# Routing and tile tables moved to VectorE, the three-part split of k and q moved into PSUM

### Which function is being tuned?

```python
x = L0_attn_x                                   # 8 sequences x 512 tokens x 128, float32
# attention, 16 heads of 8, random Fourier features (no softmax)
q, k, v = x @ Wq.T + bq, x @ Wk.T + bk, x @ Wv.T + bv
p = einsum('blhd,dm->blhm', q, proj_mat) / sqrt(8)        # the same for k
q_prime = concatenate([cos(p), sin(p)], -1) / sqrt(128)
kv  = einsum('blhm,blhd->bhmd', k_prime, v)
out = einsum('blhm,bhmd->blhd', q_prime, kv).reshape(B, L, 128) @ Wo.T + bo
x = layernorm(x + out)
# 8 experts of 128 -> 512 -> 128, the two largest logits of each token
route_w = softmax(x @ Wr + br); mask = one_hot(top_k(route_w, 2)).sum(-2)
routed = route_w * mask; routed = routed / routed.sum(-1, keepdims=True)
h = relu(einsum('bsd,edh->ebsh', x, W1) + b1)
x = layernorm(x + einsum('bse,ebsd->bsd', routed, einsum('ebsh,ehd->ebsd', h, W2) + b2))
```

### What was edited?

- GpSimd no longer splits k and q. ScalarE evicts the projection to a bf16 part, TensorE subtracts that part in PSUM (a product with minus the identity in bf16), ScalarE evicts the next part, and so on: three evictions and two subtractions a side, in place of two evictions on ScalarE and three operations on GpSimd. The factor TURN goes into the weights. Sequence 0 keeps the old split, on VectorE.
- The choice of experts, its one-hot masks, the labels of the rows and the slots of the picks go from GpSimd to VectorE, with fewer operations.
- Both tables of tiles are made on VectorE with one tile per partition; TensorE spreads the columns over the partitions.
- GpSimd takes nine squares of a sequence instead of seven, and starts the eight sends in unit 15 together.
- kv's first step goes from unit 4 to 5, the logits from unit 9 to 10.
- In the expert tiles the row numbers have two sets of buffers, so VectorE waits for the sends of a round earlier; ScalarE reads each tile's expert singly instead of eight at a time.

```diff
-KV_STEP = [4, 5, 6, 7, 8, 9, 10, 11]
-KV_LAST = [5, 5, 6, 7, 8, 9, 10, 11]
-N_WLOADS = 12
+KV_STEP = [5, 5, 6, 7, 8, 9, 10, 11]
+N_WLOADS = 13
 N_SETUP = 8
-POOL_SQ = (1, 3, 4, 6, 8, 10, 12)
+POOL_SQ = (2, 3, 4, 6, 7, 8, 10, 11, 12)
...
+            def part_off(b, side, i):
+                pe.wait_ge(s["neg_ok"], 1)
+                wait(pe, "kq"[side] + "_ev", 3, b, i - 1)
+                pe.matmul(misc[:, side, :], negb[:, :], parts[:, side, i, :], start=False, stop=True,
+                          skip_group_check=True).then_inc(s["kq"[side] + "_off"], 1)
...
+            def table_turn(k, n, o, *free):
+                pe.wait_ge(s["cols_ok"], k + 1)
+                if free:
+                    wait(pe, *free)
+                for i, col in enumerate((e_col, row_col)):
+                    mm = pe.matmul(o[:, P + i * P:P + i * P + n], col[0:n, :].broadcast_to([n, P]), ident[0:n, 0:n],
+                                   start=True, stop=True, skip_group_check=True)
+                mm.then_inc(s["cols_mm"], 1)
...
-                    for step in (k for k, at in enumerate(KV_LAST if last else KV_STEP) if at == u):
-                        kv_product(b, step, *(("raw_ev", 1, b, 3) if first else ("bp_ev", 1, 0, 2) if last
-                                                             else ("xT_ev", 1, b, 2)))
+                    for step in (k for k, at in enumerate(KV_STEP) if at == u):
+                        kv_product(b, step, *(("bp_ev", 1, 0, 2) if last else ("k_ev", 3, b, 4)))
                     if u == 4 and not first:
                         wo_product(b - 1)
+                    if u == 2 and not last:
+                        project(0, 0, b + 1, "xT_ev", 1, b, 2)
+                    if u in (3, 4) and not last:
+                        part_off(b + 1, 0, u - 3)
                     if u == 6 and not last:
-                        project(0, 1, b + 1, *(("v_ev", 1, b, 1) if first else ("y_ok", 1, b, 0)))
-                    if u == 7 and not last:
-                        project(1, 1, b + 1, "k_ev", 1, b, 2)
-                    if u == 8 and not first:
-                        rows_T(b - 1, *(("b2_ok", 1, 0, 2) if last else ("q_ev", 1, b, 2)))
+                        project(1, 1, b + 1, *(("raw_ev", 1, b, 3) if first else ("y_ok", 1, b, 0)))
+                    if u in (7, 8) and not last:
+                        part_off(b + 1, 1, u - 7)
                     if u == 9 and not first:
+                        rows_T(b - 1, *(("b2_ok", 1, 0, 2) if last else ("q_ev", 3, b, 4)))
+                    if last and u == 10:
+                        table_turn(0, EARLY_TILES, misc[:, 1, :], "xr_ev", 1, b, 0)
+                    if u == 10 and not first:
                         logits(b - 1, "xr_ev", 1, b, 0)
                     if u == 12:
                         kv_turn(b)
+                    if u == 13:
+                        out_product(b, 0, 0, *(("q_ev", 3, b, 4) if first else ("lg_ok", 1, b, 0)))
+                        out_product(b, 0, 1)
                         if not first:
-                            ranks(b - 1, "lg_ok", 1, b, 0)
-                    if u == 13:
-                        out_product(b, 0, 0, *(("q_ev", 1, b, 2) if first else ("based", 1, b, 0)))
-                        out_product(b, 0, 1)
+                            ranks(b - 1, "kv_ev", 1, b, 1)
                     if u == 14:
...
-            def proj_evac(b, side, bank):
-                wait(act, "kq"[side] + "_mm", 1, b, 1)
-                wait(act, "split", 6, b, 3 * side - 3)
-                wait(act, "parts_out", 32, b, 16 * side - 16)
-                act.activation(parts[:, side, 0, :], misc[:, bank, :], ACT.Identity,
-                               bias=bqk_t[:, side:side + 1], scale=TURN)
+            def proj_evac(side, bank):
+                act.wait_ge(s["kq"[side] + "_mm"], 1)
+                act.activation(parts[:, side, 0, :], misc[:, bank, :], ACT.Identity, bias=bqk_t[:, side:side + 1])
                 act.activation(qk_f[:, side, :], misc[:, bank, :], ACT.Identity,
-                               bias=bqk_t[:, side:side + 1], scale=TURN).then_inc(s["kq"[side] + "_ev"], 1)
...
+            def part_evac(b, side, i):
+                if i == 0:
+                    wait(act, "kq"[side] + "_mm", 1, b, 1)
+                    wait(act, "parts_out", 32, b, 16 * side - 16)
+                    if b == 1:
+                        wait(act, "split", 3, side, 3)
+                else:
+                    wait(act, "kq"[side] + "_off", 2, b, i - 2)
+                act.activation(parts[:, side, i, :], misc[:, side, :], ACT.Identity, bias=bqk_t[:, side:side + 1])\
+                    .then_inc(s["kq"[side] + "_ev"], 1)
...
-                    if u in (6, 7) and not last:
-                        proj_evac(b + 1, u - 6, 1)
-                    if u == 8 and not first:
+                    if u in (2, 3, 4) and not last:
+                        part_evac(b + 1, 0, u - 2)
+                    if u in (6, 7, 8) and not last:
+                        part_evac(b + 1, 1, u - 6)
+                    if u == 9 and not first:
...
-            now_e = [first_e]
             def steps(n, i, r):
-                if n and r == 0 and n < RUN:
-                    if n == EARLY_TILES:
-                        act.wait_ge(s["tab_ok"], 4)
-                    now_e[0] = entries(mybir.EngineType.Activation, tab_e, i, EXP - 1)
                 if n == 1:
                     out_evac(BATCH - 1)
-                if n == 8:
+                if n == 10:
                     normalize(BATCH - 1)
-                if n == 12:
+                if n == 14:
                     rows_evac(BATCH - 1)
                 if n < RUN:
-                    weights(i, r, now_e[0][r])
+                    weights(i, r, of_tile[n])
                 if 1 <= n <= RUN:
                     scale_input(*back(i, r, 1))
+                if n + 1 < RUN:
+                    if n + 1 == EARLY_TILES:
+                        act.wait_ge(s["tab_ok"], 4)
+                    of_tile.append(entry(mybir.EngineType.Activation, n + 1))
...
+            def chosen(b):
+                hold(dve, "idx_ok", 1, b, 1)
+                for k in range(TOPK):
+                    ins = dve.tensor_tensor(hot[:, k, :, :], over(iota[:, :].unsqueeze(1), tile8),
+                                            over(idx8[:, :, k:k + 1], tile8), ALU.is_equal)
+                ins.then_inc(s["hot_ok"], 1)
+                wait(dve, "hot_ok", 1, b, 1)
+                dve.tensor_tensor(picks[:, :], hot[:, 0, :, :].rearrange("p t e -> p (t e)"),
+                                  hot[:, 1, :, :].rearrange("p t e -> p (t e)"), ALU.add).then_inc(s["picked"], 1)
+            def labels(b):
+                wait(dve, "scattered", 16 * TOPK * LT, b, 0)
+                wait(dve, "wload", 16 * N_WLOADS, 1, 0)
+                wait(dve, "top_ok", 1, b, 1)
+                wait(dve, "idx_ok", 1, b, 1)
+                dve.tensor_tensor(rows_s[:, :, P + 2:XW], top8[:, :, 0:1], top8[:, :, 1:2], ALU.subtract)
+                dve.tensor_copy(rows_s[:, :, P:P + 1], idx8[:, :, 0:1])
+                dve.tensor_scalar(rows_s[:, :, P + 1:P + 2], rows_s[:, :, P + 1:P + 2], float(LEN), None, ALU.add)\
+                    .then_inc(s["meta"], 1)
+            def slots_of_picks(b):
+                wait(dve, "slot_ok", 1, b, 1)
+                for k in range(TOPK):
+                    ins = dve.tensor_tensor(slot_k[:, k, :, :], hot[:, k, :, :], slot_m[:, :, :], ALU.mult)
+                ins.then_inc(s["slotk_ok"], 1)
...
+            def early_counts():
+                dve.wait_ge(s["split"], 6)
+                dve.wait_ge(s["based"], EARLY_BATCHES)
+                dve.memset(ones_e, 1.0)
+                dve.memset(used, 0.0)
+                dve.tensor_scalar(ceil_at, base_0[:, :], -1.0 / P, MAGIC_LAST, ALU.mult, ALU.add)
+                rchain(dve.tensor_scalar(floor_at, base_0[:, :], -1.0 / P, -MAGIC_LAST, ALU.mult, ALU.add))
+                rchain(dve.scalar_tensor_tensor(out=cnt, in0=base[:, :], scalar=1.0 / P, in1=floor_at,
+                                                op0=ALU.mult, op1=ALU.add))
+                rchain(dve.tensor_scalar(full, cnt, MAGIC, -MAGIC, ALU.add, ALU.add))
+                rchain(dve.tensor_tensor_scan(cum, ones_e, full, 0.0, ALU.mult, ALU.add))
+            def place(n, sums, steps):
+                rchain(dve.tensor_scalar(ended[0:n, :], sums[0:n, :], tile_col[0:n, :], None, ALU.is_le, ALU.add,
+                                         accum_out=e_col[0:n, :]))
+                rchain(dve.scalar_tensor_tensor(out=gone[0:n, :], in0=ended[0:n, :], scalar=1.0, in1=steps[0:n, :],
+                                                op0=ALU.mult, op1=ALU.mult, accum_out=start_col[0:n, :]))
+            def early_places():
+                n = EARLY_TILES
+                place(n, cum, full)
```

(99 more changed lines are left out.)

162 lines of the change are left out of this document (32 added, 130 removed).

### What did one profiled run look like?

One profiled execution on the slowest core, in us unless ns is written; L12 is line 12 of the kernel. 1 busy time (PEld: TensorE's weight loads), 2 busy tenths in 40 slices (PEclk: granted clock), 3 DMA queues, 4 the chain that ended last, 5 costly groups with the idle time before them and its releaser, 6 DMA issues.

```text
span 536.9 us, 13097 instructions
## 1 busy us (share of the span) xinstructions
PE 479.5 (89%) x4205; PEld 295.6 (55%) x4205; DVE 432.4 (81%) x907; ACT 379.4 (71%) x533; POOL 420.2 (78%) x474
## 2 busy tenths in 40 slices
PE   6798889999999999999999999699899889999814
PEld 3443344444444444444444444249899789999802
DVE  6769988997997997997997988667577787677554
ACT  2697689789789789789789788474655345555326
POOL 2179659899899899999999979875677787677735
PEclk9799999999999999999999999799999989999967
DMA  3576605704713713713612610032222233222184
GB/s 86 166 215 173 159 1 126 200 32 124 196 56 105 202 49 100 195 62 97 173 48 83 160 42 2 0 83 58 58 62 80 72 105 88 72 72 61 36 293 181
DMA packets 44446, 56.02 MB, mean 104 GB/s; under 512 B 8779, under 2 KB 31541, under 8 KB 44381
## 3 DMA queue, kind: packets, MB, share of 16 engines
q1 hardware_dynamic: 39493, 45.86, 31.3%
q0 software_dynamic: 4320, 8.95, 5.1%
q10 hardware_dynamic: 568, 0.38, 0.2%
HBM read 37.22 MB, written 17.94 MB: 103 GB/s over the span
## 4 chain that ended last, share of the span: by engine, by line
POOL 49%; PE 24%; issue 10%; DVE 7%; DMA 4%; SPq 1%; ACT 1%; DVEq 0%; POOLq 0%; ACTq 0%
POOL feats L1429 16%; POOL routed_dram L1560 12%; PE ang L786 8%; PE ang L795 8%; POOL parts L356 3%; POOL parts L358 3%; POOL qk_f L354 3%; DVE turns L1069 2%; DMA expert_dram<-feats 2%; DVE feats L1077 2%; POOL hot L1539 2%; POOL rstd L1437 1%; PE misc L603 1%; POOL expert_dram L1590 1%; POOL slot_k L1552 1%
## 5 line engine op out<-in xcount | busy, mean ns | idle before, releaser
L1069 DVE TENSOR_SCALAR turns<-ang 128x1024 f16<-128x1024 f32 x128 | 155.3, 1216 | 35.0 <-PE ang L574 24.3
L873 ACT ACTIVATE feats<-ang 128x1024 f32<-128x1024 f32 x128 | 131.8, 1029 | 59.1 <-PE ang L583 57.5
L1429 POOL TENSOR_TENSOR feats<-feats 128x1024 f32<-128x1024 f32 x56 | 111.3, 1994 | 35.6 <-ACT feats L874 35.3
L874 ACT ACTIVATE feats<-ang 128x1024 f32<-128x1024 f32 x128 | 131.4, 1027 | 0.0
L1077 DVE TENSOR_TENSOR feats<-feats 128x1024 f32<-128x1024 f32 x72 | 109.3, 1518 | 1.3 <-ACT feats L874 1.3
L1560 POOL DMA_INDIRECT routed_dram<-rows_s,slots x64 | 81.1, 1267 | 20.3 <-issue 18.0
L1590 POOL DMA_INDIRECT expert_dram<-feats x71 | 69.8, 983 | 25.9 <-DVE feats L1353 14.8
L583 PE MATMUL ang<-turns,negi 128*128 128x512 f16 x256 | 78.1, 386 | 10.3 <-DVE turns L1069 9.7
L786 PE MATMUL ang<-feats 128*128 128x128 f32 x568 | 76.6, 278 | 4.2 <-DVE feats L1308 3.3
L795 PE MATMUL ang<-experts,feats 128*128 x568 | 76.5, 278 | 2.4 <-DVE feats L1316 2.3
L944 ACT ACTIVATE feats<-experts 128x644 f32 x71 | 52.1, 734 | 35.9 <-DVE feats L1353 28.8
(11 more groups left out here) (195 smaller groups left out, 596.9 us busy)
## 6 DMA issues: line engine op xcount, KB each, us to landing
stk<-parts_dram SPq DMA_DIRECT2D x189, 96.0 KB
parts_dram<-parts SPq DMA_DIRECT2D x16, 384.0 KB, 3.8
feats<-routed_dram SPq DMA_DIRECT2D x72, 65.5 KB, 2.2
feats<-expert_dram SPq DMA_DIRECT2D x16, 256.0 KB, 5.3
x_all<-attn_x SPq DMA_DIRECT2D x8, 256.0 KB, 4.7
experts<-ffn_W SPq DMA_DIRECT2D x8, 256.0 KB, 4.6
out<-feats SPq DMA_DIRECT2D x8, 256.0 KB, 2.0
x_in<-attn_x SPq DMA_DIRECT2D x7, 256.0 KB
```

What stands on the lines that cost most here:

```text
L873: act.activation(f[:, 0, :], a, ACT.Sin, scale=TWO_PI)
L874: act.activation(f[:, 1, :], a, ACT.Sin, scale=TWO_PI / 2).then_inc(s["sines"], 1)
L1069: dve.tensor_scalar(turns[:, u % 2, :], ang[:, slot(ph, u), :], MAGIC, -MAGIC, ALU.add, ALU.add)\
L1429: pool.tensor_tensor(f, f, f, ALU.mult).then_inc(s["sq_p"], 1)
```

### What were the times without the change?

| what | before |
|---|---|
| median of 3 executions | 538.36 us |
| profiled execution: its time, its span | 538.76 us, 536.9 us |
| TensorE matmul (PE) busy | 479.5 us (89%) |
| VectorE (DVE) busy | 432.4 us (81%) |
| GpSimd (POOL) busy | 420.2 us (78%) |
| ScalarE (ACT) busy | 379.4 us (71%) |
| chain that ended last, by engine | POOL 49%, PE 24%, issue 10%, DVE 7%, DMA 4% |
| largest lines of that chain | GpSimd's squares L1429 16%, GpSimd's sends L1560 12%, expert layers L786 and L795 8% each |
| one square of 128x1024, mean | GpSimd 1994 ns (x56), VectorE 1518 ns (x72) |

### Faster or slower?

The edit cost 5.2% of the run time.

The kernel takes 566.98 us (median of 10 executions, 565.75 to 570.55), against 539.51 us for the kernel before measured with it. The ratio is 1.0515, with a 95% interval of 1.0485 to 1.0545: 27.5 us slower. The profiled execution took 566.02 us, its span is 564.1 us, that of before 536.9 us.

The account below looks back on a forecast made before the run. With GpSimd relieved, TensorE was to bound the sequences. Gains of 2 us (sequences 1 to 6), perhaps 1 (sequence 0), 4 (last sequence) and 3 (expert tiles) summed to 10 us: 528.5 us predicted, range 519 to 538 us.

Parts of the forecast that it names:

- then has several us to spare: Sequences: GpSimd, losing splits of about 7.6 us a sequence and gaining two squares of about 2 us, has several us free.
- becomes the bound: Sequences: with GpSimd relieved, TensorE, busy for 39.56 of 41.04 us, sets the pace.
- the sequences 1 to 6 gain at most about 0.3 us each: Sequences 1 to 6, bound by TensorE: a gain of at most about 0.3 us each, 2 us in all.
- the 1.1 to 1.2 us that were forecast: TensorE in a sequence: four subtractions of 512 columns cost 1.1 to 1.2 us of its 1.48 us free.
- The sum: Whole kernel: the gains in the sequences, the last sequence and the expert tiles come to 10 us.
- perhaps 1: Sequence 0: a gain of perhaps 1 us.
- I take 4 us: Last sequence: picks and table move from GpSimd to VectorE; 4 us gained of TensorE's 4.5 us wait.
- has 10 us free there: Last sequence: VectorE has 10 us free to take the picks and the table from GpSimd.
- I take 3 us: Expert tiles: second set of row numbers ends VectorE's 6.5 us of waits for landed sends; 3 us gained.
- The way to the other side: Sequences: TensorE's subtractions await ScalarE, small operations delay VectorE's roundings; 2 us each over seven, 545 us; slower by over 1%: 0.11.

### Why was the prediction wrong?

The main cause of the outcome, 566.98 us in place of 539.51, is a wait that no sum of busy times shows. Of the 27.5 us, 15.9 go when one addition of two tables of 32 numbers per partition (picks, the sum of the two one-hot masks, on VectorE since the change) is written so that it reads one operand from SBUF instead of two: with that alone the kernel took 551.1 us instead of 567.0. The addition takes 0.19 us, but in sequences 1 to 6 it started under one of GpSimd's squares and took 1.77 us, ending with the square; the eviction of kv stood behind it on VectorE, and TensorE, which needs kv for the output, stood still for 2.00 us. The page "SBUF — State Buffer" of the Trainium skill (section "Who interferes with whom") says that a VectorE instruction with two SBUF inputs and a GpSimd instruction that reads SBUF block one another, the later one fully, and that a reduction never does on this chip; this case's traces agree: 1.77 us for the addition, 0.22 us for the reduction under the same squares. With the split of k and q and seven squares back on GpSimd, where no square runs at that moment, the addition with two operands took 0.19 us too.

A sequence of 41.05 us became one of 45.24 us in three steps, each read from a run (sequence 4, counted from 0, from the first of its 16 roundings on VectorE to the first of the next sequence's):

| what was in the kernel | sequence 4, us | added, us | TensorE idle in it, us |
|---|---|---|---|
| before | 41.05 | | 1.48 |
| routing on VectorE, kv and the logits a unit later; split and seven squares on GpSimd, picks not under a square | 42.13 | 1.08 | 2.67 |
| and the split in PSUM, nine squares, picks with one operand | 43.69 | 1.56 | 4.06 |
| and picks with two operands (the kernel after) | 45.24 | 1.55 | 5.29 |

The 1.56 us are the split in PSUM: with seven squares instead of nine beside it a sequence still took 43.70 us. In sequences 1, 3 and 5 about 1.5 us more were lost at the lowered clock of TensorE (0.64 of full speed on average over 4.7 us in sequence 5), right behind its standstill. With picks as a reduction the clock did not fall there, and sequences 3 and 5 took as long as their neighbours.

Point by point:

- GpSimd, rid of the splits, "then has several us to spare": right. Its busy time fell from 38.01 to 30.22 us a sequence. But in no run did that make a sequence shorter than the 41.05 us of the kernel before.
- With GpSimd relieved, TensorE, busy for 39.56 of 41.04 us, "becomes the bound", and with it "the sequences 1 to 6 gain at most about 0.3 us each": wrong, and this is the step that failed. The four subtractions cost TensorE 0.9 us of streaming, a little less than the 1.1 to 1.2 us that were forecast, and its busy time of 39.95 us would still have fitted into 41. But TensorE works in program order and waits there for two other engines: for ScalarE between the subtractions (1.03 us ahead of the second one of q) and, at the hand-over of kv, for VectorE (2.00 us). Its idle time rose from 1.48 to 5.29 us a sequence. The sum set busy times against the period and gave these waits nothing. It also gave the operations that came to VectorE no price in sequences 1 to 6. Instead of gaining 2 us the six sequences lost 28.9.
- Sequence 0, a gain of "perhaps 1": it gained 2.1 us in the kernel after; it routes no earlier sequence, so the wait of picks can't stand in it. With picks as a reduction, which changes nothing in it, it gained 0.6 us, so the size of this gain is uncertain.
- "I take 4 us" in the last sequence, since the picks and the table of 40 tiles, for which TensorE had waited behind GpSimd, went to VectorE: TensorE's wait of 4.5 us for the picks is gone, but the sequence, measured up to the first expert tile, takes 54.72 us instead of 53.31. The table of the tiles now stands ahead of VectorE's roundings in units 5, 7 and 11: unit 5 (from one rounding to the next) takes 5.38 us instead of 3.20, unit 7 takes 5.09 instead of 2.87. Units 0 to 10 together take 32.22 us instead of 28.62, while unit 12, where the picks had been waited for, falls from 5.26 to 2.38. The timeline of the kernel after shows small operations under GpSimd's squares again:

```profile
349.19 1.89 POOL L1521 TENSOR_TENSOR feats<-feats 128x1024 f32<-128x1024 f32 x1 [0.35 <-ACT feats L914]
...
349.42 1.69 DVE L1266 TENSOR_SCALAR qk_f<-base 128x8 f32<-128x8 f32 x1
...
351.02 0.16 DVE L1267 TENSOR_SCALAR qk_f<-base 128x8 f32<-128x8 f32 x1
...
356.03 1.89 POOL L1521 TENSOR_TENSOR feats<-feats 128x1024 f32<-128x1024 f32 x1 [2.00 <-ACT feats L914]
...
356.34 1.61 DVE L1277 SCALAR_TENSOR_TENSOR qk_f<-qk_f 40x8 f32<-40x8 f32 x1
```

  Two operations on eight numbers per partition take 1.69 and 1.61 us under a square; the next one like the first, behind the square, takes 0.16 us. The second of the two reads two operands, the first only one. That VectorE "has 10 us free there" was true and did not help: the new pieces stand ahead of roundings, and units 5 and 7 grew by 2.2 us each.
- "I take 3 us" in the expert tiles, for VectorE's waits of 6.5 us for landed sends of results, which the second set of row numbers was to end: 0.8 us came (144.79 us from the first to the last tile instead of 145.57; 143.3 to 144.9 us in the six kernels of the experiments, which have the second set too). Those waits are gone, but others stand just ahead of tile 40. GpSimd, with two sends a tile there, the last sequence's rows and the results, falls behind; ScalarE waits 4.5 us for an addition of GpSimd's, and TensorE, behind ScalarE and VectorE, 2.4 us. Then TensorE waits 1.9 us for routed rows to come in; the queue that loads them (SP) had waited 5.7 us for the last sequence's sends to land. The waits of the kernel after, 374 to 534 us (total, times, longest):

```profile
ACT feats L1003 <- POOL feats L1566: 9.4, 14, 4.5
...
PE ang L816 <- DVE feats L1397: 4.0, 4, 2.4
PE ang L805 <- DMA feats<-routed_dram: 2.1, 2, 1.9
...
SPq L481 <- DMA routed_dram<-rows_s,slots: 5.7, 1, 5.7
```

- The way to the other side was named with its place: small operations on VectorE delay its roundings, and TensorE's subtractions wait for ScalarE; 2 us a sequence, 545 us. Both happened. The 2 us were less than half of what came (4.8 us a sequence on average), since the wait for GpSimd's square and the lowered clock were not in them; it was held unlikely, with 0.11 for slower by over 1%.

Open in part: the 1.08 us a sequence that stay when neither the split in PSUM nor a long wait of picks is in the kernel. Putting the logits back in their units moved time between units 8, 11 and 12 and left the sequence at 42.14 us. In both kernels TensorE's added idle time stands at the hand-over of kv (1.31 us with the logits late, 0.96 us with the logits early, 0.10 us or less before each product there in the kernel before), behind what VectorE does for the routing. That taking the choice off VectorE as well would bring back 41.05 us was not run. Open, too, are 3.0 of the 16 us that writing picks with one operand gave back: they lie in the last sequence and the expert tiles, where the addition had not waited.

### What carries over to other kernels?

Work taken from GpSimd to VectorE is not priced by its own length while GpSimd keeps long operations on SBUF: a VectorE operation of 0.2 us that reads two SBUF operands can cost the rest of a GpSimd operation of 1.9 us, so look at what runs on GpSimd at that moment, or give the operation one operand (a reduction over both). What counts is then what stands behind it in program order; at the hand-over of kv nearly all of it was paid (1.55 us a sequence, of 1.58 us that the addition waited), whatever the busy shares say. And a 96% busy engine need not be the bound where work goes to and fro between engines: first look for the unit of the loop in which each waits for the other.

### What did the runs show of the hardware?

- VectorE's addition of two 128x32 tables took 0.19 us alone and 1.77 us under GpSimd's square of 128x1024; the pair of comparisons took 0.31 us and, in another order, 1.50 us. The same sum as a reduction took 0.22 us under the square.
- It is not two operands alone: a TENSOR_SCALAR with one SBUF tensor of 128x8 took 1.69 us under a square, and another like it 0.16 us as the square ended. The page "SBUF — State Buffer" of the Trainium skill (section "Who interferes with whom") counts this operation, in its two-port modes, among those that contend with GpSimd; the trace agrees in the wait, and does not show the mode.
- After a standstill of 2.00 us TensorE's granted clock fell in sequence 5 (0.64 on average over the next 4.7 us, so at 1.2 GHz for a part of it, from 2.4), in sequences 1 and 3 likewise, and stayed at 1.00 in sequence 4 behind the same standstill; what decides between the two was not tested. With the standstill at 0.44 us the clock stayed at 1.00 over the whole of sequence 4, and sequences 3 and 5 were as short as it.
